# The half of x that is needed first arrives transposed in blocks and is finished by VectorE

## The diff under test

Half t=1 of sequence 0 no longer lands in rows for TensorE to transpose. Eight DMAs of 64 KB (two feature blocks k by four groups g of 32) bring it with its 32x32 blocks already in their transposed places, in runs of 32 floats; a VectorE transpose per k then turns the inside of each 32x32 block, into SBUF (x01, x11). High and low parts and the sums read these copies, no longer PSUM; the ScalarE copy that kept x01 is gone. The rows of half t=1, needed much later for the residual, are loaded by one DMA behind the first expert chunk. The routing input cond_8 is loaded by GpSimd's queue in place of ScalarE's. TensorE has 10 matmuls on zeros (5 calls) in place of 8, then tile 0 starts directly: each matmul waits for its own operands, gate and up interleaved, with 2 matmuls on zeros between the k=0 and the k=1 part in place of the 3 ahead of the tile; the transposes of half t=0 follow the tile. ScalarE loads the Exp table early by a dummy activation. The core of the diff:

```diff
-    WARM = 4
+    WARM = 5
-        x01 = w2_t[:, 0:HALF]
+        x0_raw = f_raw[:, 0:KH * HALF].rearrange("p (k n) -> p k n", k=KH)
+        x01, x11 = (w2_t[:, k * HALF:(k + 1) * HALF] for k in range(KH))
-        def load_x_tile(eng, i):
-            eng.dma_start(xo[:, 0, TH + i, :], x_v[0, :, TH + i, :]).then_inc(x_tile_loaded[i], 16)
+        def load_x_block(eng, k, g):
+            eng.dma_start(x0_raw[g * QB:(g + 1) * QB, k, :].rearrange("j (r i) -> j r i", i=QB),
+                          in_blocks(x[0, HALF:S, :], k, g)).then_inc(xb_loaded[k], 16)
 # SyncE
+            for g in (0, 1):
+                load_x_block(sp, 0, g)
             load_first("g", shared_gate, 0, first_loaded["g"])
-            for i in (0, 2):
-                load_x_tile(sp, i)
+            load_x_block(sp, 1, 0)
             load_first("u", shared_up, 0, first_loaded["u"])
             load_x(0, 0)
...
                         if C == CHUNKS:
+                            sp.wait_ge(x_turned, KH)
+                            load_x(0, 1)
 # GpSimd
+            pool.dma_start(logit[:, :, :], cond_8.partition_broadcast(P)).then_inc(cond_loaded, 16)
 # ScalarE
-            sc.dma_start(logit[:, :, :], cond_8.partition_broadcast(P)).then_inc(cond_loaded, 16)
-            for i in (1, 3):
-                load_x_tile(sc, i)
+            for k, g in ((0, 2), (0, 3), (1, 2), (1, 3), (1, 1)):
+                load_x_block(sc, k, g)
+            sc.wait_ge(zeros_ready, 1)
+            sc.activation(table_seed[:, 5:6], zeros[:, 0:1], ACT.Exp)
+            sc.wait_ge(x_turned, 1)
+            sc.activation(xT_hi[0][:, 2, :], x01, ACT.Copy).then_inc(x_hi_done, 1)
             sc.wait_ge(route_neg, 1)
...
-            sc.wait_ge(x_transposed, 1)
-            sc.activation(xT_hi[0][:, 2, :], acc[:, 1, 0, :], ACT.Copy).then_inc(x_hi_done, 1)
             hi_block("u", 0, first_loaded["u"], first_hi_done["u"])
...
                 if n == 0:
-                    sc.wait_ge(x_split, KH)
-                    sc.activation(x01, acc[:, 1, 0, :], ACT.Copy).then_inc(x01_kept, 1)
                     hi(0, "d")
 # VectorE
+            def x0_turn(k):
+                ve.wait_ge(xb_loaded[k], 16 * GROUPS)
+                ve.transpose((x01, x11)[k], x0_raw[:, k, :]).then_inc(x_turned, 1)
+            x0_turn(0)
             ve.wait_ge(cond_loaded, 16)
             for b in range(B):
                 ve.max(top[:, b, :], logit[:, b, :]).then_inc(route_dve, 1)
...
             lo_block("g", 0, first_hi_done["g"], first_split["g"])
-            ve.wait_ge(x_transposed, KH)
-            ve.tensor_copy(xT_hi[0][:, 3, :], acc[:, 1, 1, :]).then_inc(x11_hi_done, 1)
-            x_lo(1)
+            x_lo(1, 0)
+            x0_turn(1)
+            ve.wait_ge(x_turned, KH)
+            ve.tensor_copy(xT_hi[0][:, 3, :], x11).then_inc(x11_hi_done, 1)
+            x_lo(1, 1)
 # TensorE
+                pe.wait_ge(first_hi_done["g"], 1)
+                pe.wait_ge(x_hi_done, 1)
+                add(gate, gh0, xh0, start=True)
+                pe.wait_ge(first_split["g"], 1)
+                add(gate, gl0, xh0)
+                pe.wait_ge(x_split, 1)
+                add(gate, gh0, xl0)
+                idle_product(2)
+                pe.wait_ge(x11_hi_done, 1)
+                add(gate, gh1, xh1)
+                add(gate, gl1, xh1)
+                pe.wait_ge(first_hi_done["u"], 1)
+                add(up, uh0, xh0, start=True)
+                add(up, uh0, xl0)
+                add(up, uh1, xh1)
+                pe.wait_ge(x_split, KH)
+                add(gate, gh1, xl1, stop=True).then_inc(gate_done, 1)
+                add(up, uh1, xl1)
+                pe.wait_ge(first_split["u"], 1)
+                add(up, ul0, xh0)
+                add(up, ul1, xh1, stop=True).then_inc(up_done, 1)
+                turn_x()
...
-            pe.wait_ge(ident_ready, 1)
-            turn_x(1)
-            idle_product(3)
             waiting = []
```

More of the change, by code:

```diff
@@ L240, in adaln_moe_ffn @@
         x_loaded = [sem(f"x_loaded{t}") for t in range(2)]
-        x_tile_loaded = [sem(f"x_tile_loaded{i}") for i in range(TH)]
+        xb_loaded = [sem(f"xb_loaded{k}") for k in range(KH)]
+        x_turned = sem("x_turned")
         first_loaded = {p: sem(f"first_loaded_{p}") for p in ("g", "u")}
@@ L248, in adaln_moe_ffn @@
         x_split = sem("x_split")
-        x01_kept = sem("x01_kept")
         x_summed = sem("x_summed")
@@ L324, in adaln_moe_ffn @@
         inner_act = (act[:, 0, :], act[:, 1, :], h32[:, 0, :], h32[:, 1, :])
-        TILE_ORDER = (1, 0, 3, 2)
         X1_ORDER = ((1, 0), (0, 0), (1, 1), (0, 1))
@@ L680, in _ @@
             for k in range(KH):
-                sc.wait_ge(x_transposed, KH + k + 1)
+                sc.wait_ge(x_transposed, k + 1)
                 sc.activation(xT_hi[0][:, k, :], acc[:, 0, k, :], ACT.Copy).then_inc(x0_hi_done, 1)
@@ L794, in prepare, with x_lo @@
                     lo(C, "d")
[L796 to L803, removed]
+            def x_lo(t, k):
+                if t:
+                    ve.wait_ge((x_hi_done, x11_hi_done)[k], 1)
+                else:
+                    ve.wait_ge(x0_hi_done, k + 1)
+                ve.tensor_tensor(xT_lo[0][:, 2 * t + k, :], (x01, x11)[k] if t else acc[:, 0, k, :],
+                                 xT_hi[0][:, 2 * t + k, :].bitcast(fp32), ALU.subtract).then_inc(x_split, 1)
             def x_sums(n):
                 if n == 0:
-                    ve.wait_ge(x01_kept, 1)
-                    ve.wait_ge(x_transposed, 4)
+                    ve.wait_ge(x_turned, KH)
+                    ve.wait_ge(x_transposed, KH)
                     ve.tensor_tensor(x_sum[XT1], x01, acc[:, 0, 0, :], ALU.subtract).then_inc(x_summed, 1)
@@ L811, in x_sums @@
                     ve.wait_ge(x_summed, 1)
-                    ve.tensor_tensor(x_sum[XV2], x_sum[XT1], acc[:, 1, 1, :], ALU.add).then_inc(x_summed, 1)
+                    ve.tensor_tensor(x_sum[XV2], x_sum[XT1], x11, ALU.add).then_inc(x_summed, 1)
                 elif n == 2:
-                    ve.tensor_tensor(x_sum[XV3], x01, acc[:, 1, 1, :], ALU.add).then_inc(x_summed, 1)
+                    ve.tensor_tensor(x_sum[XV3], x01, x11, ALU.add).then_inc(x_summed, 1)
                 else:
@@ L967, in add_moe @@
                     q = 2 * (1 - u) + i
[L968 to L972, removed]
+                    ve.wait_ge(x_loaded[1 - u], 16 * b + 16)
                     ve.wait_ge(c_rows_loaded[1 - u], ROWS * (b + 1))
@@ L1041, in _, with lo_block @@
             ve.memset(zeros[:, :], 0.0).then_inc(zeros_ready, 1)
+            def lo_block(piece, i, hi_sem, done):
+                ve.wait_ge(hi_sem, 1)
+                ve.tensor_tensor(block_of_first(w_lo, piece, i), block_of_first(w_raw, piece, i),
+                                 block_of_first(w_hi, piece, i).bitcast(fp32), ALU.subtract).then_inc(done, 1)
+            def x0_turn(k):
+                ve.wait_ge(xb_loaded[k], 16 * GROUPS)
+                ve.transpose((x01, x11)[k], x0_raw[:, k, :]).then_inc(x_turned, 1)
+            x0_turn(0)
             ve.wait_ge(cond_loaded, 16)
@@ L1047, in _ @@
             ve.memset(gain[:, :], 1.0).then_inc(route_dve, 1)
[L1049 to L1052, removed]
             ve.wait_ge(first_loaded["g"], 16)
@@ L1062, in _ @@
                 lo_block(piece, 1, hi_done[piece], split[piece])
-            x_lo(0)
+            for k in range(KH):
+                x_lo(0, k)
             ve.wait_ge(route_dve, B + 1)
@@ L1346, in final, with turn_x @@
                         last.then_inc(sum_done, 1)
[L1348 to L1358, removed]
+            def turn_x():
+                pe.wait_ge(ident_ready, 1)
+                pe.wait_ge(x_loaded[0], 16)
+                for k in range(KH):
+                    for i in range(TH):
+                        last = pe.transpose(acc[:, 0, k, i * P:(i + 1) * P],
+                                            xo[:, 0, i, k * P:(k + 1) * P], ident[:, :])
+                    last.then_inc(x_transposed, 1)
             def idle_product(n):
@@ L1366, in first_tile @@
             def first_tile():
[L1368 to L1389, removed]
@@ new lines, in first_tile, with add @@
+                gate, up = (turn[:, bank, :] for bank in HEAD_BANKS[0])
+                (gh0, gl0, xh0, xl0), (gh1, gl1, xh1, xl1) = (w_term(0, G0 + k, 0, 2 + k) for k in range(KH))
+                (uh0, ul0, _, _), (uh1, ul1, _, _) = (w_term(0, PR3 + k, 0, 2 + k) for k in range(KH))
+                def add(o, w, xs, start=False, stop=False):
+                    return pe.matmul(o, w, xs, start=start, stop=stop, skip_group_check=True)
+                pe.wait_ge(first_hi_done["g"], 1)
+                pe.wait_ge(x_hi_done, 1)
```

## The program it belongs to

```python
def cond(x, logits):                       # x (2, 1024, 256), logits (2, 8)
    w, sel = top_k(softmax(logits), 2); w = w / w.sum(-1, keepdims=True)
    mlp = lambda x, g, u, d: (gelu_tanh(x @ g) * (x @ u)) @ d      # 256 -> 1024 -> 256
    return sum_of_2_experts(w, mlp(x, gate[sel], up[sel], down[sel])) \
           + mlp(x, shared_gate, shared_up, shared_down)

def ffn(h):
    sel = argmax(softmax(gelu(h[:, -1] @ Wp1 + bp1) @ Wp2 + bp2))
    r = gelu(h @ W1[sel] + b1[sel]) @ W2[sel] + b2[sel]            # 256 -> 512 -> 256
    return h + 0.3 * (r @ Wo + bo)

out = x + ffn(cond(x, cond_8))
```

## Baseline

| | |
|---|---|
| time, median of 3 runs (lowest to highest) | 429.14 us (428.63 to 429.91) |
| profiled execution: its own time / its span | 428.68 us / 426.8 us |
| TensorE busy (PE), share of the span | 422.4 us, 99% |
| weight loads of TensorE (PEld) | 350.5 us, 82% |
| VectorE (DVE) / ScalarE (ACT) / GpSimd (POOL) busy | 364.0 / 297.1 / 11.5 us |
| mean granted clock of TensorE | 0.999 |
| chain that ended last: share of PE / ACT | 98% / 1% |

### One profiled run, no edit

The page is one execution under the profiler, slowest core; times in us unless marked ns, Lnnn a source line. Parts: engine busy times, 40 slices in busy tenths (PEclk is TensorE's granted clock), DMA queues, the critical chain, the costliest instruction groups (busy, mean ns, idle before and its releaser), DMA issues.

```text
span 426.8 us, 6485 instructions
## 1 busy us (share of the span) xinstructions
PE 422.4 (99%) x1979; PEld 350.5 (82%) x1979; DVE 364.0 (85%) x633; ACT 297.1 (70%) x531; POOL 11.5 (3%) x22
## 2 busy tenths in 40 slices
PE   8999999999999999999999999999999999999997
PEld 5888888888888888888888787888888888889897
DVE  4987889999898999879889888898989997689883
ACT  5566686677878777776787978778788775676530
POOL 2800000000000000000000000000000000000000
PEclk9999999999999999999999999999999999999999
DMA  8522831211111121111112012611111002205253
GB/s 246 165 71 60 180 107 49 76 49 52 50 52 48 50 76 44 55 50 55 45 50 75 26 49 84 144 57 51 51 49 49 2 35 89 75 0 112 98 174 125
DMA packets 47409, 31.76 MB, mean 74 GB/s; under 512 B 20272, under 2 KB 45616, under 8 KB 47376
## 3 DMA queue, kind: packets, MB, share of 16 engines
q1 hardware_dynamic: 46288, 30.29, 24.5%
q0 software_dynamic: 512, 0.66, 0.7%
q10 hardware_dynamic: 576, 0.40, 0.3%
HBM read 27.15 MB, written 4.19 MB: 73 GB/s over the span
## 4 chain that ended last, share of the span: by engine, by line
PE 98%; ACT 1%; issue 0%; DVE 0%; ACTq 0%
PE turn L1185 63%; PE acc L1185 32%; PE acc L1393 1%; PE acc L1355 1%; ACT L576 1%; ACT turn L640 0%; PE turn L1376 0%; ACT h_hi L631 0%; ACT xT_hi L676 0%; PE turn L1381 0%; PE turn L1377 0%; PE turn L1384 0%; PE turn L1388 0%; PE turn L1385 0%; DVE xo L1121 0%
## 5 line engine op out<-in xcount | busy, mean ns | idle before, releaser
L1185 PE MATMUL turn<-xT_hi,w_lo 128*128 128x512 f32 (+1 forms) x368 | 140.3, 381 | 0.2 <-ACT turn L640 0.2
L1185 PE MATMUL turn<-xT_hi,w_hi 128*128 128x512 f32 (+1 forms) x368 | 139.8, 380 | 0.0
L1185 PE MATMUL turn<-xT_lo,w_hi 128*128 128x512 f32 (+1 forms) x368 | 139.8, 380 | 0.0
L631 ACT ACTIVATE h_hi<-h 128x512 fp32r<-128x512 f32 x96 | 60.3, 628 | 44.1 <-DVE h L860 44.1
L870 DVE TENSOR_TENSOR h_lo<-h,h_hi 128x512 fp32r<-128x512 f32 x96 | 66.8, 696 | 19.1 <-ACT h_hi L631 17.4
L1185 PEld LDWEIGHTS turn<-xT_hi,w_lo 128*128 128x128 f32 x368 | 69.2, 188 | 14.3 <-ACT turn L640 1.3
L1185 PEld LDWEIGHTS turn<-xT_hi,w_hi 128*128 128x128 f32 x368 | 69.2, 188 | 13.2
L1185 PEld LDWEIGHTS turn<-xT_lo,w_hi 128*128 128x128 f32 x368 | 69.2, 188 | 12.9
L1185 PE MATMUL acc<-h_hi,w_lo 128*128 128x512 f32 x192 | 75.0, 391 | 0.0
L1185 PE MATMUL acc<-h_hi,w_hi 128*128 128x512 f32 x192 | 74.7, 389 | 0.0
L1185 PE MATMUL acc<-h_lo,w_hi 128*128 128x512 f32 x192 | 74.7, 389 | 0.0
(11 more groups left out here) (166 smaller groups left out, 467.5 us busy)
## 6 DMA issues: line engine op xcount, KB each, us to landing
w_raw<-n_L_cond_skill_gate_dram SPq DMA_DIRECT2D x16, 256.0 KB, 3.0
w_raw<-in_L_cond_skill_up_dram SPq DMA_DIRECT2D x16, 256.0 KB, 2.8
w_raw<-n_L_cond_skill_down_dram SPq DMA_DIRECT2D x16, 256.0 KB, 2.7
w_raw<-_L_cond_shared_down_dram SPq DMA_DIRECT2D x8, 256.0 KB, 2.7
w_raw<-_L_cond_shared_gate_dram SPq DMA_DIRECT2D x7, 256.0 KB, 2.9
w_raw<-in_L_cond_shared_up_dram SPq DMA_DIRECT2D x7, 256.0 KB, 2.9
out_dram<-xo SPq DMA_DIRECT2D x7, 256.0 KB, 3.0
xo<-in_x_dram SPq DMA_DIRECT2D x3, 512.0 KB, 5.3
```

What stands on the lines that cost most here:

```text
L631: sc.activation(h_hi[:, m % RING, :], h32[:, m % 2, :], ACT.Copy).then_inc(h_hi_done, 1)
L1185: ins = pe.matmul(o, l, r, start=start and i == 0, stop=stop and i == len(passes) - 1, skip_group_check=True)
```

## A guess before measuring

TensorE, busy 99% of the span, was taken as the bound. The first matmul 1.9 us earlier, half of that not kept, put tile 1 0.6 to 0.9 us earlier; forecast 428.3 us, range 427.0 to 429.5.

## Measured

New time over old: 1.0033, so close to no change.

The changed kernel takes 430.02 us (median of 11, 429.36 to 432.04) against 429.14 us (428.62 to 429.91): ratio 1.0033, 95% interval 1.0022 to 1.0045, slower by 0.88 us in the medians. The 11 executions fall into two groups. Six have a mean granted clock of TensorE of 1.000 and a median of 429.83 us; five have 0.995 or 0.996 and a median of 431.37 us. The profiled execution is one of the first group: 429.36 us, span 427.5 us, against 426.8 us.

What follows compares the result with a forecast made beforehand.

Steps and rivals of the forecast that it cites:

- The step that failed: VectorE before tile 1: low part of k=0, then turn, copy and low part of k=1, 0.7 us each; k=1 near 7.6.
- the sum: TensorE's start: k=1 near 7.6, nine matmuls to 9.7, half t=0 transposes to 10.6; tile 1 0.6 to 0.9 us earlier.
- The first part: Kernel start: k=0 blocks land 2.4 us after issue, near 4; first matmul near 5.6 against 7.47, 1.9 us earlier.
- VectorE's later queue: Behind tile 1: half t=0 low parts and sums come later on VectorE, but still ahead of tiles 2 to 4.
- The stated way to a slower kernel: Small-run blocks delay gate, up, row loads, or VectorE delays tiles 2 to 4; tile 1 a microsecond later; 430.2 us; slower: 0.12.

## Review

### Why the prediction was wrong

It gave 428.3 us, with a range up to 429.5 and a chance of 0.12 for slower by over 0.3%; measured were 430.02 us against 429.14, slower by 0.33%. In what follows k=0 and k=1 are the two feature blocks of half t=1, each brought by four 64 KB loads; the turn is VectorE's transpose of one of them; tile 1 and tile 4 are the second and the fifth product of TensorE.

**The main cause.** The last 64 KB block of x's k=1 part lands too late, because it shares the DMA engines with bulk loads that the other queue starts beside it: up weights (128 KB, issued at 2.77), the rows of half t=0 (512 KB, at 3.30) and more. The block, issued at 2.87, landed 4.21 us later in one profile of the changed kernel and 4.78 in another, and VectorE waited for it. In the first of them, from 6.0 to 7.1 us, packets of SyncE's queue took 99.7% of the time of the 16 DMA engines while the last 52 packets of ScalarE's queue, which carries the block, went through. With the bulk loads held back about 1.2 us and nothing else altered, ScalarE's queue had no packet left at 6.0, all blocks landed within 3.3 us of their issue, and the kernel took 428.63 us where the changed kernel on the same chip took 429.98 and the old one 428.86. With the block moved into the other queue, ahead of the bulk loads, it landed after 3.7 us, and the kernel took 428.37 us against 428.80 for the old kernel. The Trainium skill, "DMA: Bandwidth & Descriptors", section "Issuing engines are not separate DMA queues", says that transfers started by different engines run on the same 16 DMA engines and interleave; the 4.21 and 4.78 us against at most 3.3 us agree.

**The step that failed.** For k=1 the sum had no wait for a load. It took a landing at 2.4 us, a median from loads later in the kernel, for the k=0 blocks, and then let only VectorE's own work set the time of k=1, at about 7.6 us. The first part was right in the profile of the changed kernel: k=0 was in place at 4.07 (forecast near 4), and the first matmul started at 5.59 (forecast 5.6). But the k=1 matmuls started at 8.33, behind 0.73 us of VectorE waiting for the block; in the two kernels with the block in time they started at 7.63 and 7.67, as forecast. Tile 1 starts 4.2 us after the turn of k=1 in every profile at full clock, apart from the one with the transposes moved (4.28). To start before the old kernel's 11.18, the turn must start before 6.98; it started at 7.10 and 7.67 in the changed kernel, and at 6.41 and 6.44 in the two with the block in time, which put tile 1 at 10.61 and 10.64, 0.57 and 0.54 us before the old kernel's.

**A second fault of the sum.** Added up as it stands, 7.6 us, nine matmuls at 0.23 and 1.03 us of transposes give tile 1 at 10.7, some 0.5 us earlier; the prediction made it 0.6 to 0.9, and the forecast took 0.84 off the time, for which it shows no row. Even with the block in time the two kernels gained only 0.43 and 0.23 us in the medians, and the 95% intervals of both ratios reach 1.

**What was left out: the clock.** The sum priced every matmul at 0.23 us. The late part leaves TensorE with three matmuls, two short ones on zeros and a pause of 1 us or more, and in 8 of 21 executions of the changed kernel the mean granted clock is 0.995 or 0.996 and the time about 1.5 us more (431.37 against 429.83 in the first set). None of the 20 executions of the two kernels with the block in time shows that. No trace shows such an execution of the changed kernel itself. One shows the kernel with the two matmuls on zeros in the pause left out: the clock fell to 0.50 from about 9.3 to 12.7 us, and tile 1 came 1.6 us later after its operands than usual. With ten matmuls on zeros none of seven executions fell, and the time was still 430.00 us, so the clock explains the upper group and not the 0.7 us of the lower one. The Trainium skill, "TensorE: Matmul & The Clock Gate", section "What's actually happening", says that the monitor's windows run freely and do not restart with the kernel. That fits a fall in some executions and not in others; no run here shows the windows.

**VectorE's later queue.** The prediction held that low parts and sums come later but ahead of tiles 2 to 4. They miss tile 4: in the two profiles of the changed kernel it starts 10.18 and 10.14 us after tile 1, against 9.73 before. The product on VectorE that tile 4 waits for starts 2.44 us later than before (20.67 against 18.23). Of that 1.51 us is there already at the product of tile 0 (12.97 against 11.46), which waits behind the low parts of half t=0, whose transposes now follow tile 0; most of the rest is one subtraction of 1.77 us beside GpSimd's. In the first profile this wait is 0.45 of the 0.56 us that tile 4 loses, in the second 0.41 of 1.10. It is not what makes the kernel slower, though. With the transposes of half t=0 moved forward again tile 4 followed tile 1 after 9.72 us, but the block was late there too and the kernel took 429.97 us. With the bulk loads held the wait was still there (10.23 us), and the kernel took 428.63. What it does there is eat the gain: of the 0.57 us won at tile 1 only 0.07 is left at tile 4 (20.84 against 20.91) in that profile.

**The stated way to a slower kernel.** 430.2 us was near the measured time, in part by luck. It had the small blocks hold up the weights and rows, or VectorE's later queue hold up the tiles. The first was turned round: the weights and rows held up the block, and the rows of half t=0 landed 5.2 and 5.6 us after their issue, against 5.6 before. The second came true at tile 4, with 0.4 us in place of a microsecond.

**What adds up.** In all eight profiles the span ends 405.9 to 406.1 us after tile 4 starts (426.8 − 20.91 = 405.89 before, 427.5 − 21.47 = 406.03 after, 426.4 − 20.46 = 405.94 with the block moved; the repeat of the change 428.1 − 22.01 = 406.09). What tile 4 loses or gains, the end gets whole.

**What stays open.** Which of the held loads delays the block most, and whether the 128-byte runs or the bytes count, was not separated. Why the block lands sooner in some executions than in others is open too.

### What to carry to other kernels

A time from issue to landing belongs to what else is in flight: price a load at the start of a kernel by loads at the start of a kernel, and put the last piece that the first product needs ahead of every bulk load on all queues, not only on its own. A chain that starts earlier is worth only as much as its last operand is earlier. When a change thins out TensorE's work near the start, look at the granted clock of many executions, since a single profile at full clock hides it.

### What was not expected of the hardware

With one and the same order of issues on all queues, the same 64 KB block landed after 4.21, 4.56, 4.78, 4.92 and 5.45 us in five profiles, a spread of 1.2 us. The turn of k=1 started 7.10, 7.46, 7.67, 7.81 and 8.34 us into the span, that of k=0 between 3.94 and 4.64.

One VectorE subtraction of the changed kernel took 1.77 us in place of 0.68. It reads two SBUF tensors and ran while GpSimd subtracted two SBUF tensors; the view of GpSimd after the change:

```profile
17.98 1.62 POOL L483 TENSOR_TENSOR wo_lo<-wo_raw,wo_hi 128x512 fp32r<-128x512 f32 x1
```

It began at 18.37 and ended at 20.14, some 0.5 us behind GpSimd's end at 19.60, not far from the 0.68 us that it takes alone. In the kernel before, a subtraction that started at 18.89 beside the same work of GpSimd (17.84 to 19.47) ended at 20.02, again some 0.5 us behind it, and so took only 1.13 us. What the meeting costs depends on when it falls. The Trainium skill, "SBUF — State Buffer", section "Who interferes with whom", says that a VectorE instruction with two SBUF inputs contends with a GpSimd instruction that reads SBUF; the 1.77 against 0.68 us agrees.
